# A graph-network layer with a routed feed-forward layer: VectorE's loop for crowded edges written with about 110 instructions in place of 450

## What was changed

In the body of VectorE's loop for crowded edges (`add_chunk`) each pair of destination tiles had two subtractions for the two tile offsets, two comparisons, and one addition for each tile, each followed by a wait and a clear of its own semaphore. Now one comparison over 256 columns, which subtracts the pair's offset in the same instruction, covers the pair, and one addition covers its two tiles; the waits on VectorE's own semaphore are gathered into one at the end. The text of the loop in VectorE's instruction stream goes from about 450 instructions to about 110. The other engines' loops and all that is outside the loop stay as they were.

```diff
             def add_chunk(chunk):
-                def one(ins):
-                    ins.then_inc(g_own, 1)
-                    taken(e, g_own)
-
                 taken(e, g_load, 32)
                 e.tensor_copy(g_ki[0:EDGE_ROWS, 0:1], g_key[0:EDGE_ROWS, 1:2]).then_inc(g_idx, 1)
+                e.tensor_copy(g_lo[0:EDGE_ROWS, 0:1], g_key[0:EDGE_ROWS, 0:1]).then_inc(g_own, 1)
+                taken(e, g_own)
                 for pair in PAIRS:
-                    one(e.tensor_scalar(g_lo[0:EDGE_ROWS, 0:1], g_key[0:EDGE_ROWS, 0:1], float(-pair * P), None, ALU.add))
-                    one(e.tensor_scalar(g_lo[0:EDGE_ROWS, 1:2], g_lo[0:EDGE_ROWS, 0:1], float(-P), None, ALU.add))
-                    one(e.tensor_scalar(g_onehot[0:EDGE_ROWS, 0, :], iota16[0:EDGE_ROWS, 0:P], g_lo[0:EDGE_ROWS, 0:1],
-                                        None, ALU.is_equal))
-                    e.tensor_scalar(g_onehot[0:EDGE_ROWS, 1, :], iota16[0:EDGE_ROWS, 0:P], g_lo[0:EDGE_ROWS, 1:2],
-                                    None, ALU.is_equal).then_inc(g_hot, 1)
+                    n = min(CHUNK, TILES - pair)
+                    e.tensor_scalar(g_onehot[0:EDGE_ROWS, 0:CHUNK, :].rearrange("p a b -> p (a b)"), iota16[0:EDGE_ROWS, :],
+                                    g_lo[0:EDGE_ROWS, 0:1], float(-pair * P), ALU.subtract, ALU.is_equal).then_inc(g_hot, 1)
                     taken(e, g_sum)
-                    for h in range(min(CHUNK, TILES - pair)):
-                        extra = XT[:, pair + h, :, :].rearrange("p a b -> p (a b)")
-                        one(e.scalar_tensor_tensor(out=extra, in0=bank[6][:, h * D:(h + 1) * D], scalar=scales[:, 1:2],
-                                                   in1=extra, op0=ALU.mult, op1=ALU.add))
+                    extra = XT[:, pair:pair + n, :, :].rearrange("p t a b -> p (t a b)")
+                    e.scalar_tensor_tensor(out=extra, in0=bank[6][:, 0:n * D], scalar=scales[:, 1:2], in1=extra,
+                                           op0=ALU.mult, op1=ALU.add).then_inc(g_own, 1)
+                taken(e, g_own, len(PAIRS))
                 e.memset(g_lo[:, 0:1], 0.0).then_inc(g_done, 1)
```

## The program it belongs to

```python
# x: (6250, 256) f32; src, dst: (100000,) i32, sorted by dst
def _L0_gnn_ref(x, edge_index, w1, b1, w2, b2):
    def mlp(h):
        return jax.nn.relu(h @ w1 + b1) @ w2 + b2
    row, col = (edge_index[0], edge_index[1])
    msgs = mlp(x[col])
    agg = jax.ops.segment_sum(msgs, row, num_segments=x.shape[0])
    return mlp(x + agg)
...
edge_index = jnp.stack([src, dst])
x = x + _L0_gnn_ref(_layernorm(x, axis=-1), edge_index, L0_gnn_w1, ...)
x = x + _L0_ffn_ref(_layernorm(x, axis=-1)[None], L0_ffn_Wr, ...)[0]   # mean-routed, top 2 of 8 experts
return x
```

## Baseline

| | |
|---|---|
| time before, median of 3 (lowest to highest) | 1011.94 us (1009.54 to 1011.99) |
| the profiled execution's own time | 1009.55 us |
| its span | 1007.8 us |
| PE busy | 922.2 us (92%) |
| DVE busy | 783.4 us (78%), 2245 instructions |
| POOL busy | 611.0 us (61%) |
| ACT busy | 568.9 us (56%) |
| chain that ended last | PE 68%, DVE 14%, ACT 8%, issue 4%, POOL 3%, DMA 2% |
| DMA queues of kind "instruction" | q8: 43 packets, 0.70 MB; q14: 43 packets, 0.34 MB |

### Profiler output for the unedited kernel

The page is one execution under the profiler, slowest core; times in us unless marked ns, Lnnn a source line. Parts: engine busy times, 40 slices in busy tenths (PEclk is TensorE's granted clock), DMA queues, the critical chain, the costliest instruction groups (busy, mean ns, idle before and its releaser), DMA issues.

```text
span 1007.8 us, 15925 instructions
## 1 busy us (share of the span) xinstructions
PE 922.2 (92%) x5067; PEld 547.1 (54%) x5067; DVE 783.4 (78%) x2245; ACT 568.9 (56%) x1143; POOL 611.0 (61%) x635
## 2 busy tenths in 40 slices
PE   4899995779999999899999999999479999999996
PEld 2455552335555555455555555555255667766675
DVE  7889996985777767756776876875778888889995
ACT  6899972434455355254455454454377676566661
POOL 2112115767777777777777777777106677576774
PEclk8899897999999999999999999999789999999999
DMA  9877876434333334334333434333120000100001
GB/s 304 122 119 170 137 182 198 130 77 114 121 104 112 100 121 117 98 102 130 109 97 113 122 97 124 106 97 100 33 94 6 22 22 22 43 22 21 22 22 63
DMA packets 61740, 98.66 MB, mean 98 GB/s; under 512 B 9014, under 2 KB 47399, under 8 KB 61655
## 3 DMA queue, kind: packets, MB, share of 16 engines
q0 software_dynamic: 26640, 61.37, 25.2%
q1 hardware_dynamic: 34426, 35.31, 10.9%
q10 hardware_dynamic: 588, 0.93, 0.3%
HBM read 77.79 MB, written 19.78 MB: 97 GB/s over the span
## 4 chain that ended last, share of the span: by engine, by line
PE 68%; DVE 14%; ACT 8%; issue 4%; POOL 3%; DMA 2%; SPq 0%; DVEq 0%; ACTq 0%; POOLq 0%
PE bank L1343 25%; PE bank L1491 12%; PE bank L1477 11%; PE bank L1333 7%; PE bank L1324 6%; PE bank L1363 3%; POOL G L818 2%; ACT XT L968 1%; PE bank L1218 1%; PE bank L1373 1%; ACT XT L942 1%; PE bank L1233 1%; DVE XT L1559 1%; DVE G L1926 1%; ACT XT L932 1%
## 5 line engine op out<-in xcount | busy, mean ns | idle before, releaser
L883 POOL DMA_INDIRECT G<-table,edge_row x355 | 355.6, 1002 | 115.1 <-issue 106.9
L1343 PE MATMUL bank<-G,MHL 128*128 128x512 f16 x1372 | 355.4, 382 | 0.2 <-DVE XT L1955 0.2
L1028 ACT ACTIVATE G<-bank 128x512 f16<-128x512 f32 x343 | 203.9, 597 | 217.0 <-PE bank L1333 216.7
L1343 PEld LDWEIGHTS bank<-G,MHL 128*128 128x128 f16 x1372 | 133.2, 97 | 97.2 <-issue 3.3
L1333 PE MATMUL bank<-G 128*128 128x256 f16 x686 | 135.8, 279 | 11.2 <-DVE G L1926 11.0
L1926 DVE TENSOR_TENSOR G<-iota_two,in_cell 128x512 f16<-128x512 f16 x343 | 143.6, 419 | 0.0
L1924 DVE TENSOR_TENSOR G<-iota_two,in_cell 128x256 f16<-128x256 f16 x343 | 99.5, 290 | 46.5 <-PE bank L1333 21.6
L1491 PE MATMUL bank<-MHL 128*128 128x256 f16 (+1 forms) x1176 | 130.6, 273 | 0.5 <-DVE MHL L2043 0.3
L1491 PEld LDWEIGHTS bank<-MHL 128*128 128x128 f16 (+1 forms) x1176 | 115.2, 98 | 16.7 <-DVE MHL L2043 0.7
L1333 PEld LDWEIGHTS bank<-G 128*128 128x128 f16 x686 | 66.8, 99 | 94.1 <-DVE G L1926 17.2
L1477 PE MATMUL bank<-G,MHL 128*128 128x512 f16 x528 | 115.9, 379 | 1.9 <-ACT G L1100 1.9
(11 more groups left out here) (345 smaller groups left out, 1239.9 us busy)
## 6 DMA issues: line engine op xcount, KB each, us to landing
X<-in_L_gnn_b POOLq DMA_DIRECT2D x12, 512.0 KB, 9.5
zb_table<-G SPq DMA_DIRECT2D x12, 512.0 KB, 3.0
table<-MHL SPq DMA_DIRECT2D x12, 512.0 KB, 4.1
XT<-zb_table SPq DMA_DIRECT2D x12, 512.0 KB, 4.0
G<-table,edge_row POOLq DMA_INDIRECT x355
out<-G SPq DMA_DIRECT2D x11, 512.0 KB, 2.9
X<-in_x SPq DMA_DIRECT2D x2, 1536.0 KB, 14.8
X<-in_x SPq DMA_DIRECT2D x2, 1024.0 KB, 10.7
```

The lines of the kernel that those rows point to most:

```text
L883: e.indirect_dma_start(rows[g % RING][:, j, :], None, table, bass.IndirectOffsetOnAxis(ap=edge_row[:, at:at + 1], axis=0),).then_inc(s_row ...
L1028: e.activation(blocks[c % ARING].rearrange("p a b -> p (a b)")[:, 0:n], bank[3 + c % 2][:, 0:n], ACT.Copy).then_inc(s_ev, 1)
L1343: ins = e.matmul(bank[1 + m][:, :], MHL[:, t, h * D + m * P:h * D + (m + 1) * P], blocks[c % ARING].rearrange("p a b -> p (a b)"), start=( ...
```

## Forecast, written ahead of the run

The prediction took VectorE's jump over the unrun loop as the bound, at most 4.0 us to gain, perhaps capped at 2.8 us by TensorE's jump; 1011.9 - 3.0 = 1008.9 us, range 1006.5 to 1012.0 us.

## On the chip

The edit hardly moved the run time (-0.19%).

| | before | changed |
|---|---|---|
| median (lowest to highest), 14 runs each | 1011.66 us (1009.35 to 1012.75) | 1009.08 us (1006.98 to 1012.01) |
| ratio, 95% interval | | 0.9981 (0.9972 to 0.9990) |
| span of the profiled execution | 1007.8 us | 1010.2 us |

The change makes the kernel 0.19% faster: 1.9 us by the ratio, with an interval of 1.0 to 2.8 us. The two medians lie 2.6 us apart; the text goes by the ratio. No run here executes the rewritten loop, so its own speed isn't measured. The profiled execution of the changed kernel was the longest of its 14 (1012.01 us), so its span can't be set against the one of before. The stretch around the branch can, measured from an event ahead of it.

A forecast was written before the change was run, and what follows sets the result against it.

The forecast's parts named there:

- None of the loop's arithmetic matters, only the jump: VectorE's loop for crowded edges never runs on these inputs, so only the jump over it can change the time.
- VectorE's idle time would come down to SyncE's, about 2 us: VectorE's 4.97 us idle at the branch falls to SyncE's 1.97 us, so L1884 starts at about 161.2 us, 3.0 us earlier.
- At most 4.0 us can be gained: Upper limit on a cheap jump's gain: the chain holds 4.00 us of VectorE's idle time, from 160.12 us on.
- TensorE's own jump may cap the gain, at 2.8 us: TensorE jumps too, from 158.48 us; at 5 us it turns cells no earlier than 163.5 us, a gain of 2.8 us.
- the sum: Forecast gain: 2.8 to 4.0 us where the jump gets cheap, with 3.0 us taken off 1011.9 us.
- faster by over 0.3% as the likeliest case (0.47): Whole kernel: faster by more than 0.3%, chance 0.47; the predicted time was 1008.9 us.
- the case given 0.44: Whole kernel: time within 0.3% of before, chance 0.44; a plain no change was put at 1011.5 us.
- What follows moves along: Steps after VectorE's branch wait for it and shift along: the turn at 166.28 us, GpSimd's fetches from 172.99 us.
- The strongest way to the other side: Jump costs the same at any distance; shifted code makes later fetches or waits 2 us worse: 1014 us; slower had chance 0.09.

## Review

### Why the prediction was right, and where its steps missed

The main cause, outright: the loop in question never runs, and the time came from the jump over it. With about 450 instructions in the loop's body VectorE stood idle for 4.97 us between its last instruction ahead of the branch and its first behind it; with about 110 it stood idle for 1.59 us. The kernel gained less than these 3.38 us, 1.9 us (ratio 0.9981, 0.9972 to 0.9990), since TensorE makes the same branch over a body of its own, which the change left long: its compare-and-branch took 4.34 us before and 4.68 us after, and VectorE's result lay ready for 1.86 us until TensorE could turn it.

Held together, the stretch from TensorE's last matmuls ahead of the branch (L1291, start) to its first behind it (L1271, start), which turns the cells that VectorE has split, reads, with the time of each kernel beside it:

| bodies jumped over | L1291 to L1271 | ratio to the kernel before (95%) |
|---|---|---|
| both long (before) | 166.28 - 158.10 = 8.18 us | 1 |
| VectorE's short (the change) | 166.47 - 159.47 = 7.00 us | 0.9981 (0.9972 to 0.9990) |
| both short | 164.76 - 159.58 = 5.18 us | 0.9963 (0.9949 to 0.9976) |
| TensorE's short alone | 168.76 - 159.76 = 9.00 us | 1.0001 (0.9987 to 1.0015) |
| the changed code, VectorE's body padded back to its old length | 167.45 - 159.54 = 7.91 us | 0.9998 (0.9987 to 1.0009) |

One trace each carries some noise of its own. The register loads ahead of the branches took 0.8 to 1.3 us, and the two matmuls of L1291 took 0.38 us before and 0.58 us in the changed kernel, where the granted clock in the 3 us from 157 us on was 1.00 and 0.50 (the levels of 2.4 and 1.2 GHz). So the lengths differ from the measured gains by up to 0.8 us, but their order is that of the times. Taken from the end of VectorE's branch record to L1271 instead, they are 6.16 us before, 4.66 us with the change and 2.70 us with both bodies short: 1.5 and 3.5 us less, beside the 1.9 and 3.7 us measured. The two kernels that gained nothing have 6.59 us (TensorE's short alone) and 5.83 us (padded).

Point by point:

- **None of the loop's arithmetic matters, only the jump.** Right. The changed kernel executes the same number of instructions on every engine (2245 on VectorE), and with 340 memsets added to the loop that never runs the whole gain was gone (ratio 0.9998). Whether the length by itself counts, or also where it puts the code behind it, these kernels don't part.
- **VectorE's idle time would come down to SyncE's, about 2 us.** Right in kind, and nearly in size: SyncE's 1.97 us over its short body was the measure, and VectorE's came to 1.59 us, a saving of 3.4 us where 3.0 us was reckoned.
- **At most 4.0 us can be gained, since until 160.12 us the first windows are still landing.** The number stands, but the reading behind it was wrong. 160.12 us is where VectorE's branch instruction ended (160.05 + 0.07 us); the 0.91 us between VectorE's last instruction and that point hold the last 0.49 us of the load of the branch's value into a register (0.90 us long, begun at 158.8 us) and the few steps to the branch, not a wait for a transfer. In the chain, idle time called "issue" begins after what the sequencer is seen to do, so a boundary in it is to be looked up under the source line of the branch.
- **TensorE's own jump may cap the gain, at 2.8 us.** The mechanism was right; this term was mis-sized, and it set the result. The prediction let TensorE's jump begin at 158.48 us and take 5 us, ready at 163.5 us, and made the 2.8 us that this leaves the lower end of its gain. The records of the branch were already in the trace of before: a register load from 158.8 us, 0.89 us long, then the compare-and-branch from 160.1 us for 4.34 us, ready at 164.4 us. From the turn's old start of 166.28 us that leaves 1.9 us, and 1.9 us is what was measured (that close is in part luck: in the changed kernel the branch took 4.68 us). The cap should have been the likeliest case of the sum, and so the 3.0 us that went into it came out too large.
- **The time, 1008.9 us, and faster by over 0.3% as the likeliest case (0.47).** The median came out at 1009.08 us, closer than the working deserves, as the gain was 1.9 us by the ratio where 3.0 us was reckoned. At 0.19% it fell into the case given 0.44, a change within 0.3%.
- **What follows moves along.** Right up to GpSimd's fetches. From TensorE's turn to GpSimd's next fetch (L818) it is 172.99 - 166.28 = 6.71 us before, 173.20 - 166.47 = 6.73 us with the change, 171.48 - 164.76 = 6.72 us with both bodies short. GpSimd idled 5.59, 6.14 and 4.27 us before that fetch, so it had room for every shift. From that fetch to the end the traces hold 834.8, 837.0 and 835.5 us, at mean granted clocks of 0.967, 0.961 and 0.965, so that the shift reaches the end is shown by the measured ratios and not by these traces.
- **The strongest way to the other side, a jump that costs the same at any distance and later code that falls worse by 2 us.** Not seen: VectorE's idle time fell by 3.4 us, and the ratio's interval lies below 1.

### What to carry to other kernels

Code that never runs is not free when an engine has to jump over it: a fallback's unrolled body of about 450 instructions cost VectorE 3.4 us in one taken branch, and a body of about 110 took that away, while with one of about 240 VectorE was idle for 5.15 us again. On TensorE rolling the body into a loop cut the branch from 4.68 to 0.23 us. If several engines branch on the same value and then wait for each other, shorten the body of all of them: here one short body gained 1.9 us, the other alone nothing, both 3.7 us. Look at the records of the branch on every engine, and not only at the idle time of the one on the chain, as the second stall hides under the first.

### What the runs showed of the hardware that was not expected

- The stall shows in different places: on TensorE inside the compare-and-branch record (4337 to 4680 ns, against 232 and 362 ns over shorter bodies), on VectorE behind a record of 72 ns in all kernels.
- It looks like a step and not a slope: on VectorE 0.48 us behind the branch at about 110 instructions, 3.77 us at about 240 (one trace), 4.00 us at about 450; on TensorE 0.36 us at over 200 (one trace) and 4.34 us at over 400. Why the step lies at different lengths stays open.
- The branch records of GpSimd and SyncE, over bodies of a few and of some tens of instructions, are 53 and 50 ns long. As VectorE's 72 ns shows, such a record doesn't rule out a stall behind it; SyncE's next load started 0.5 us behind its record. Loading the one value to branch on cost 0.76 to 1.30 us on VectorE and TensorE, more than the branch itself where that doesn't stall.
